# 25 zero matmuls in place of 3 inside TensorE's program of an attention and routed-FFN layer

## The diff under test

`STEPS` gets seven steps of the form `("warm", batch, count, fill)`, one of them in place of the old `("warm", 0)`. Each waits until the bank of `fill` is free, as the fill itself will do, and writes `count` zero matmuls into it:

```diff
-    ("sc", 0, None), ("k", 1), ("sc", 1, None), ("xT", 1), ("sc", 2, None), ("q", 1), ("sc", 3, None), ("R", 0), ("v", 1),
-    ("sc", 4, None), ("sc", 5, 0), ("R", 1), ...
+    ("sc", 0, None), ("k", 1), ("sc", 1, None), ("warm", 1, 6, ("S", 2)), ("xT", 1), ("sc", 2, None), ("q", 1), ("sc", 3, None),
+    ("warm", 1, 2, ("S", 4)), ("R", 0), ("warm", 1, 2, ("S", 4)), ("v", 1),
+    ("sc", 4, None), ("warm", 1, 2, ("S", 5)), ("sc", 5, 0), ("R", 1), ...
...
-    ... ("sc", None, 13), ("R", 7), ("AV", 1, 2), ("raw", 1, 0), ("wo", 0),
-    ("ln2", 0), ("sc", None, 14), ("AV", 1, 1), ("sc", None, 15), ("warm", 0), ("x2T", 0), ...
+    ... ("sc", None, 13), ("warm", 1, 2, ("ST", 14)), ("R", 7), ("AV", 1, 2), ("raw", 1, 0), ("wo", 0),
+    ("ln2", 0), ("warm", 0, 3, ("up1", 0, 0)), ("sc", None, 14), ("AV", 1, 1), ("sc", None, 15), ("warm", 0, 8, ("up1", 0, 0)), ("x2T", 0), ...
...
                 if kind == "warm":
-                    wait_taken(pe, ("S", 15))
-                    keep_warm(bank[0], 3)
+                    wait_free(pe, s[3])
+                    keep_warm(ps_of(s[3]), s[2])
                     return
```

## The program it belongs to

```python
x = x + tanh(g_xattn) * attention(layernorm(x), ctx, ctx)   # 16 heads of 16, causal, softmax, out @ wo.T
h = layernorm(x)
scores = softmax(h @ gate_w.T + gate_b)                     # 8 experts
top_v, top_i = top_k(scores, 2)
for e in range(8):
    gate = (top_i == e).sum(-1) * top_v.sum(-1)
    inter = h @ wi.T + bi + (h @ lora_A[e].T) @ lora_B[e].T   # 1024 wide
    out += gate[..., None] * (relu(inter) @ wo.T + bo)
x = x + tanh(g_ffn) * out
```

## Where the time went without the edit

| what | us |
|---|---|
| median of 2 runs | 131.42 (129.84 and 133.0) |
| the profiled execution, device time | 128.31 |
| the profiled execution, slowest core (core 2), first to last instruction | 126.0 |
| spans of the eight cores in it | 123.7 to 126.0 |

### Profiler output for the unedited kernel

The page is one execution under the profiler, slowest core; times in us unless marked ns, Lnnn a source line. Parts: engine busy times, 40 slices in busy tenths (PEclk is TensorE's granted clock), DMA queues, the critical chain, the costliest instruction groups (busy, mean ns, idle before and its releaser), DMA issues.

```text
span 125.8 us, 2769 instructions; the slowest of 8 cores (123.7 to 126.0 us)
## 1 busy us (share of the span) xinstructions
PE 109.3 (87%) x1087; PEld 90.2 (72%) x1087; DVE 80.2 (64%) x216; ACT 55.1 (44%) x101; POOL 51.6 (41%) x74
## 2 busy tenths in 40 slices
PE   6995999289889699889979399999999979999991
PEld 2355998069666455556558069999998969999980
DVE  2780799963437797857436824644799897763462
ACT  4374882330529888658373230107345300355400
POOL 7069696933127999934240300000440600015500
PEclk9999999955999999999999955579999999999999
DMA  3979992100000000000000000000000000002002
GB/s 87 254 175 308 337 339 55 42 0 0 0 5 0 0 8 0 5 3 5 0 0 0 0 5 0 0 0 0 0 5 0 0 3 5 0 0 83 0 0 83
DMA packets 5228, 5.69 MB, mean 45 GB/s; under 512 B 864, under 2 KB 4832, under 8 KB 5216
## 3 DMA queue, kind: packets, MB, share of 16 engines
q1 hardware_dynamic: 5216, 5.52, 14.5%
HBM read 5.00 MB, written 0.52 MB: 44 GB/s over the span
## 4 chain that ended last, share of the span: by engine, by line
PE 54%; DVE 16%; POOL 14%; ACT 8%; DMA 3%; issue 3%; SPq 0%; ACTq 0%
PE psum L426 30%; PE psum L446 8%; POOL w_lo L1023 4%; POOL early L1042 4%; PE psum L579 4%; DMA early<-in_wkT 3%; POOL wk_lo L1019 3%; PE psum L553 2%; PE psum L514 2%; DVE q_lo L890 2%; POOL wb_lo L1023 2%; PE psum L590 2%; ACT wk_hi L654 2%; PE psum L564 2%; PE psum L522 1%
## 5 line engine op out<-in xcount | busy, mean ns | idle before, releaser
L1047 POOL TENSOR_TENSOR h_lo<-late,h_hi 128x512 fp32r<-128x512 f32 x7 | 9.0, 1288 | 39.5 <-DVE h_hi L974 39.5
L749 ACT ACTIVATE late<-psum,bi_sb 128x256 f32<-128x256 f32 x32 | 12.9, 475 | 20.8 <-PE psum L426 20.7
L878 DVE TENSOR_REDUCE neg_max<-psum 128x2 f32<-128x256 f32 (+1 forms) x32 | 16.2, 550 | 6.5 <-PE psum L527 6.4
L1042 POOL TENSOR_SCALAR_AFFINE_SELECT early<-early 128x256 f32<-128x256 f32 x32 | 12.7, 423 | 11.0 <-ACT early L691 11.0
L691 ACT ACTIVATE early<-psum 128x768 f32<-128x768 f32 x16 | 13.0, 811 | 8.0 <-PE psum L514 7.7
L514 PE MATMUL psum<-q,k_hi_lo 32*128 32x256 f32 (+1 forms) x64 | 9.0, 296 | 2.1 <-ACT early L691 1.9
L970 DVE TENSOR_TENSOR late<-late 128x512 f32<-128x512 f32 x8 | 5.9, 743 | 7.2 <-ACT late L749 6.0
L514 PEld LDWEIGHTS psum<-q,k_hi_lo 32*128 32x128 f32 x64 | 6.4, 182 | 5.5 <-issue 5.3
L426 PE MATMUL psum<-xT_hi,wi_hi 128*128 128x256 f32 x32 | 10.2, 320 | 0.0
L522 PE MATMUL psum<-k_hi_lo,q 32*128 32x128 f32 (+1 forms) x64 | 10.1, 336 | 0.0
L426 PE MATMUL psum<-xT_lo,wi_hi 128*128 128x256 f32 x32 | 9.9, 308 | 0.0
(11 more groups left out here) (159 smaller groups left out, 307.0 us busy)
## 6 DMA issues: line engine op xcount, KB each, us to landing
late<-in_wiT SPq DMA_DIRECT2D x2, 512.0 KB, 8.8
late<-in_w2T SPq DMA_DIRECT2D x1, 1024.0 KB, 11.5
xin<-in_x SPq DMA_DIRECT2D x2, 256.0 KB, 5.0
cin<-in_ctxT SPq DMA_DIRECT2D x2, 256.0 KB, 5.8
late<-in_bT SPq DMA_DIRECT2D x1, 512.0 KB, 9.3
out<-late SPq DMA_DIRECT2D x4, 128.0 KB, 1.8
early<-in_wkT SPq DMA_DIRECT2D x1, 256.0 KB, 4.0
early<-in_wqT SPq DMA_DIRECT2D x1, 256.0 KB, 6.3
```

The costliest lines, as they stand in the source:

```text
L749: last = nc.scalar.activation(dst[:, i, :], ps[:, i * SEQ:(i + 1) * SEQ], ACT.Relu, bias=bi_sb[:, c:c + 1])
L878: last = v.tensor_reduce(neg_max[:, quad, j0:j0 + 2, t], pair_of(fill)[:, :, P * t:P * (2 * t + 1)], AX.X, ALU.max, negate=True)
L1042: p_.affine_select(out=blk, in_=blk, pattern=[[0, 2], [1, P]], compare_op=ALU.is_ge, fill=0.0, base=0, channel_multiplier=-1).then_inc(mas ...
L1047: p_.tensor_tensor(h_lo[:, slots_of(n), :], hidden[:, n % HSLOTS], h_hi[:, slots_of(n), :], ALU.subtract).then_inc(h_ready, 1)
```

## Timing with the edit

The kernel now needs 3.1% less time.

The change makes the kernel faster: 124.44 us median of 11 runs (123.53 to 130.87) against 130.16 us of 10 runs before (127.62 to 134.01). The ratio is 0.9686, with a 95% interval of 0.9626 to 0.9745, so 3.1% less, 4.1 us of the 130.16. The ratio compares only the executions in the faster of the two states that a kernel shows, and so it stands for less than the 5.7 us between the two medians. The forecast was 4.3 us less, 127.1 us against a median of 131.42 us.

A forecast was written before the change was run, and what follows sets the result against it. TensorE was taken to be slowed by two half-clock dips after its longest idle times. 3.8 us from the second plus a third of 1.6 from the first gave 4.3: 131.42 - 4.3 = 127.1 us, range 123.5 to 131.0.

The forecast's parts named there:

- The forecast's own case: Half-speed stretch at 72.7 to 82.9 us gone, the one at 28.3 to 31.7 gone in part; 4.3 us saved, chance 0.50.
- the second dip: TensorE at 1.2 GHz from 72.7 to 82.9 us on core 2; filling the idle time before x2T 0 saves 3.8 us.
- the rival of the fall put off: The clock falls at about 76 us instead, after x2T 0, for 3.4 us; 2.7 us saved, 128.7 us, chance 0.12.
- The new wait: up1 0 0 would now wait for DVE's line 964, some 0.6 us.
- The clock at 1.00 on every core: Sign of being right: granted clock 1.00 from 70 to 90 us on every core.
- The first dip: TensorE at 1.2 GHz from about 28.3 to 31.7 us on core 2, around xT 1; 1.6 us back if gone.
- The 0.4 us for `sc 2`: Part of the 1.6 us: sc 2, ahead of q 1 and partly at half speed, gives about 0.4 us.
- A third of it: The fall after xT 1's gap stays on some cores, so only a third of 1.6 us was counted.
- The cost of the added work: Zero matmuls at all seven places hidden in waits: nothing taken, bounds 0 to 1.0 us.
- a broken POOL run: Sign of being wrong: POOL's run from 39 to 53 us broken by waits for ACT.
- The pairs: Two zero matmuls each ahead of R 0, v 1, sc 5, R 7; 0.43 us each at full clock, cost taken as nothing.
- The rule on transposes: Transposes do not count as clock activity like matmuls, so x2T, AV, lg might lose the clock despite the filled gap.

The follow-up runs named there:

- e3_no_pairs: The change without its four pairs of zero matmuls (ahead of R 0, v 1, sc 5, R 7); ratio 0.966 to the kernel before.
- the version with the longer start: The change with eleven zero matmuls ahead of xT 1, ten ahead of x2T 0, 30 instead of 24 at start, two ahead of k 0; ratio 0.948.
- e7_early_too: The change with eleven zero matmuls ahead of xT 1, ten ahead of x2T 0, four more ahead of the low part of k 0; median 122.44 us.

## Afterwards

### Why the prediction was right, and where it was off

- *The case.* The forecast's own case came: the second dip gone, the first gone in part, 4.3 us against 4.1 by the ratio. The closeness is in part luck. The slowest core of the profiled executions gained 3.0 us (126.0 to 123.0), not 4.3: 3.83 at the second dip, while its `q 1` to `R 0` grew by 0.50 us (5.63 to 6.13), as the clock fell later behind the gap and more of `q 1` lay in the fall. The absolute 127.1 us was 2.7 us too high: its base, 131.42, was the middle of two executions 3.2 us apart, and the medians lie 5.7 us apart, which no trace here explains. And in the profiled run the rival of the fall put off came too, on two of eight cores, and not on the slowest. It was given as a case of its own; it is a mixture over cores.
- *The second dip.* 3.8 us were forecast, 3.83 measured, and DVE was named as the later one. The new wait is 0.26 us where some 0.6 were expected: PE's own way took longer than the sum had it. The clock at 1.00 on every core, which was to show the forecast right, was there on six of eight.
- *The first dip.* This term was mis-sized. 1.6 us were taken for core 2; without the dip `q 1` to `R 0` is 4.59 us, so 5.63 - 4.59 = 1.04 us. The 0.4 us for `sc 2` do not exist: `q 1` starts 2.12 us after `xT 1` on core 2 before and on every core after, as one of its banks is read last by DVE's low part of `xT 1`, which follows the transposes and ACT's copy and not `sc 2`. On the four cores before whose clock fell ahead of `xT 1`, it is 2.57 us, and there the full clock gives up to 1.9 us in `q 1` to `R 0` and 0.5 us ahead of it, 2.3 us in all where 2.6 were taken.
- *A third of it.* With six zero matmuls 26 of 56 cores kept the dip. The slowest core of the profiled run has it, and an early fall as well. That the early fall decides together with the first dip which core is last was not in the forecast; it is 0.8 to 1.5 us. The third had no working behind it: with a dip on nearly every second core, the slowest of eight should get little of this term, and where the rest of the 4.1 us comes from stays open.
- *The cost of the added work.* Nothing was taken; `wo 0` to `x2T 0` got 0.07 us longer, and the pair ahead of `sc 5` did not lengthen its stage: `v 1` to `wo 0` is 29.94 us before and after. But the cover is used up. The chain that ended last held the POOL run from 39 to 53 us on all eight cores before; after the change it holds no piece of POOL there on any core, and goes over PE and ACT, the pair itself in it (start, us, piece). POOL still runs without a gap in that time, so the two ways are level. In `e3_no_pairs` the chain is back on POOL on all eight cores, and the stage takes the same time (29.95 us on seven cores). The forecast had named a broken POOL run as a sign of being wrong; the chain left POOL, and the time did not move:

```profile
39.59 0.43 PE psum L421 x2
```

- *The pairs.* They were costed at nothing and given no use. In the runs without some of them a fall stood on 3 of 32 cores at a place that had none (one ahead of `v 1`, two ahead of `R 7`), which is too few to size a use.
- *The rule on transposes.* The rule of the Trainium skill, TensorE: Matmul & The Clock Gate, Part 4: PE-mode transpose, was weighed against the second term and had 0.12 with the rival that it would bring about. The transposes held the clock; the six late falls of all runs begin 2.9 to 3.1 us behind the start of `x2T 0`, at the end of `x2T`, `AV` and the eight-column `lg` (2.85 us), and the run with seventy small matmuls shows that work of that kind did not hold the clock. That these and not the transposes are to blame for the late falls was only argued.

### What to carry to other kernels

Where TensorE waits for another engine, compare not the idle time alone but the granted clock behind it, on every core: one wait of 2.2 us cost 3.8 us here, and the zero matmuls in it cost 0.07 us. Fill such a wait up to a few tenths of a microsecond: the clock never fell at the first gap with 0.74 us or less left idle, and half filled, it fell on half of the cores, and a kernel that is as slow as its slowest core gets little of that. Fill it with matmuls of many columns; one too many costs its 0.2 us.

### What the runs showed of the hardware that was not expected

- A stream of 8-column matmuls with their weight loads, busy for 1.91 us by the profile, let the clock fall on eight of eight cores as the unfilled wait does, and twelve 128-column float32 transposes in 1.53 us held it on all eight through the wait.
- In the profiled execution of the version with the longer start the mean granted clock was 1.000 on all eight cores. The Trainium skill, TensorE: Matmul & The Clock Gate, Part 1: The HAM clock gate, speaks of a limiter that lowers a die's clock to 1.95 GHz when three of its cores run dense matmuls at once. The profiled executions do not show such a state; the clocks in them are 2.4 and 1.2 GHz alone. But one execution of `e7_early_too` took 132.36 us, with a mean clock of 0.815 to 0.860 on cores 0 to 3 and 0.998 to 1.000 on cores 4 to 7. It has no trace, so which levels stand behind these means is open.
- The kernel before spread over 127.6 to 134.0 us, the version with the longer start over 122.05 to 122.45, with a mean clock of 0.999 or 1.000 on every core of its six executions. How much of the spread before comes from falls of the clock is not shown, as one execution of it has a trace.
